# A written-out tensor engine and a new order of work in a linear-attention stage

### What is the reference?

```python
y = xp[:, 0:Tv] * w_dw[:, 0] + xp[:, 1:Tv + 1] * w_dw[:, 1] + xp[:, 2:Tv + 2] * w_dw[:, 2]
x = x + jnp.einsum('btd,ed->bte', y, w_pw)
qkv = jnp.einsum('btd,ed->bte', x, w_qkv)          # 16 heads of 8
q_phi, k_phi = elu(rope(q)) + 1.0, elu(rope(k)) + 1.0
num = jnp.einsum('bthd,bthdm->bthm', q_phi, jnp.cumsum(k_phi[..., :, None] * v[..., None, :], axis=1))
denom = jnp.sum(q_phi * jnp.cumsum(k_phi, axis=1), axis=-1, keepdims=True)
attn = num / (denom + 1e-06)
gate = jax.nn.sigmoid(jnp.einsum('btd,ed->bte', delta, w_gate) + b_gate)
x = x + gate * jnp.einsum('btd,ed->bte', attn, w_o)
h = layernorm(x) * ln_g + ln_b                     # then the logits of a mixture of experts
```

### What was edited?

PE's steps are all written out, where the other engines keep their loop (`stages_written_out`). On PE each score burst is cut at its tiles; the denominators stand between the two tiles of the first burst, the transposes of x2 between those of the second. `weigh` takes all its waits at its start, then the carried products (three in the first half, four in the second), then the four blocks. The transposed reciprocals move behind the second weighing, and the transposes of z ahead of the projection of q; each of the two now waits for the other's reader of bank 7. On DVE the first rotation goes ahead of the masked chunks; the addition of epsilon stands alone ahead of the masks; `close` goes ahead of the reciprocal, `stats2` ahead of the feature map of k, `residual2` ahead of the second masks; `divide` of the batch stands at the end of the step in place of the middle of the next one. On POOL the inverse deviation of `c_` goes ahead of the last mask of the second half, and `differences` behind both. On ACT `normalise2` goes ahead of the copy of x1, `copy_rdT` behind it, and the second `exps` behind the copies of v. The core of the diff:

```diff
+        def stages_written_out(steps):
+            def batch(b):
+                return b if 0 <= b < BATCHES else None
+            for s in range(BATCHES + 3):
+                steps(batch(s - 2), s % 2, batch(s), batch(s - 1), batch(s - 3))
...  (POOL, steps)
                 if b is not None:
-                    add_chunks(b, 5, 7)
+                    add_chunks(b, 3, 7)
+                    keep_x1(b, u)
+                if c_ is not None:
+                    inverse_deviation(c_, ln2_stats, mv2, ve2, ve2_done, rstd2, rstd2_ready, shift2, shift2_ready, z_ready, negated2)
+                if b is not None:
+                    mask_last(b, 1)
                 if f is not None:
                     differences(f, u, c_)
-                if b is not None:
-                    keep_x1(b, u)
-                    mask_last(b, 1)
-                if c_ is not None:
-                    inverse_deviation(c_, ln2_stats, mv2, ve2, ve2_done, rstd2, rstd2_ready, shift2, shift2_ready, z_ready, negated2)
-                if f is not None:
                     weigh_keys(f, u)
...  (PE; scores now ends with score_tile(b, u, p, 2 * p))
+            def score_tile(b, u, p, t):
+                for g in range(4):
+                    at = (t % 2 * 4 + g) * HALF
...
             def weigh(b, u, p):
+                pe.wait_ge(state_ready, STATES * b + (2 if p == 0 else STATES))
+                pe.wait_ge(am_ready, 6 * b + 3 * p + 3)
+                pe.wait_ge(last_ready, PAIRS * b + p + 1)
                 if p == 0:
                     pe.wait_ge(den_step, 2 * b + 1)
+                for k in range(4 * p + (p == 0), 4 * p + 4):
+                    t, half = k // 2, k % 2
+                    cols = slice(t * P + half * HALF, t * P + half * HALF + HALF)
+                    nc.tensor.matmul(PS[:, 5 + half, t * HALF:t * HALF + HALF], state[:, (k - 1) % 2, (k - 1) // 2, :],
+                                     qphi[:, u, cols], start=(k == 2), stop=False, skip_group_check=True)
                 for j in range(4):
-                    if p == 0 and j in (1, 2):
-                        pe.wait_ge(state_ready, STATES * b + j)
-                    if j == 3:
-                        pe.wait_ge(last_ready, PAIRS * b + p + 1)
-                    else:
-                        pe.wait_ge(am_ready, 6 * b + 3 * p + j + 1)
-                    if p:
-                        carried_over(4 + j)
...
-            def turn_spread(b):
+            def turn_spread(b, closing):
                 pe.wait_ge(spread_ready, b + 1)
-                after_previous(pe, x2_step, b, 2)
+                if closing is not None:
+                    pe.wait_ge(z_ready, closing + 1)
...
-            def turn_x2(b, next_spread):
-                if next_spread is not None:
-                    pe.wait_ge(rdT_ready, next_spread + 1)
+            def turn_x2(b):
...
-            def turn_z(b):
+            def turn_z(b, weighed):
                 pe.wait_ge(z_ready, b + 1)
+                if weighed is not None:
+                    pe.wait_ge(rdT_ready, weighed + 1)
...  (PE, steps)
                     scores(b, u, 0, f)
                     denominators(b)
+                    score_tile(b, u, 0, 1)
...
-                    turn_spread(b)
                     scores(b, u, 1, f)
                 if c_ is not None:
-                    turn_x2(c_, b)
+                    turn_x2(c_)
+                if b is not None:
+                    score_tile(b, u, 1, 3)
                 if n is not None:
                     pointwise(n)
                 if b is not None:
                     weigh(b, u, 1)
+                    turn_spread(b, c_)
                 if f is not None:
                     turn_k(f, 1 - u)
+                if c_ is not None:
+                    turn_z(c_, b)
                 if n is not None:
                     project(n, u, "q", 0)
-                if c_ is not None:
-                    turn_z(c_)
...
-            stages(pe, steps)
+            stages_written_out(steps)
...  (ACT, steps: where things stand now)
                 if n is not None:
                     copy_xnT(n)
                 if b is not None:
-                    copy_rdT(b)
                     raw_scores(b, 1)
+                if c_ is not None:
+                    normalise2(c_)
                 if n is not None:
                     copy_x1(n, u)
+                if b is not None:
+                    copy_rdT(b)
...
+            def read_denominators(b):
+                dve.wait_ge(den_psum, b + 1)
+                after_previous(dve, spread_ready, b)
+                nc.vector.tensor_scalar(den[:, 0, :], PS[:, 6, DEN:DEN + CT * HEADS], 1e-6, None, ALU.add).then_inc(den_step, 1)
...  (DVE, steps)
                     stats(n)
+                if f is not None:
+                    rotate(f, 0)
                 if b is not None:
                     mask_chunks(b)
                 if f is not None:
-                    rotate(f, 0)
-                if c_ is not None:
-                    divide(c_)
-                if f is not None:
                     rotate(f, 1)
                 if b is not None:
+                    read_denominators(b)
                     mask_scores(b, 0)
                 if f is not None:
                     phi(f, 1 - u, 0, qphi)
+                if c_ is not None:
+                    close(c_)
                 if b is not None:
                     invert(b)
                 if c_ is not None:
-                    close(c_)
+                    stats2(c_)
                 if f is not None:
                     phi(f, 1 - u, 1, kphi)
+                if c_ is not None:
+                    residual2(c_)
                 if b is not None:
                     mask_scores(b, 1)
-                if c_ is not None:
-                    stats2(c_)
-                    residual2(c_)
                 if f is not None:
                     prefix(f, 1 - u)
+                if b is not None:
+                    divide(b)
```

More of the change, by code:

```diff
@@ L393, in steps @@
                     inverse_deviation(n, ln1_stats, mv, ve, ve1_done, rstd, rstd1_ready, shift, shift1_ready, xn_ready, negated)
-                if b is not None:
-                    add_chunks(b, 1, 3)
                 if f is not None:
@@ L398, in steps @@
                 if b is not None:
-                    add_chunks(b, 3, 5)
+                    add_chunks(b, 1, 3)
                     mask_last(b, 0)
@@ L477, in scores @@
                     pe.wait_ge(k_stacked, COPIES * (b + 1))
[L478 to L488, removed]
+                score_tile(b, u, p, 2 * p)
+            def score_tile(b, u, p, t):
+                for g in range(4):
+                    at = (t % 2 * 4 + g) * HALF
+                    for j in range(4):
+                        rows = slice(32 * j, 32 * j + HD)
+                        for half in range(2):
+                            cols = slice(t * P + half * HALF, t * P + half * HALF + HALF)
+                            mm = nc.tensor.matmul(PS[half * HALF:half * HALF + HALF, 1 + j, at:at + HALF],
+                                                  kr[rows, u, g, cols], qr[rows, u, g, cols], start=True, stop=True)
+                        if t % 2 and g == 3:
+                            mm.then_inc(scores_psum, 1)
             def weigh(b, u, p):
@@ L498, in carried_over @@
                                             start=False, stop=False, skip_group_check=True)
+                pe.wait_ge(state_ready, STATES * b + (2 if p == 0 else STATES))
+                pe.wait_ge(am_ready, 6 * b + 3 * p + 3)
+                pe.wait_ge(last_ready, PAIRS * b + p + 1)
                 if p == 0:
                     pe.wait_ge(den_step, 2 * b + 1)
-                else:
-                    pe.wait_ge(state_ready, STATES * b + STATES)
-                for j in range(4):
-                    if p == 0 and j in (1, 2):
-                        pe.wait_ge(state_ready, STATES * b + j)
-                    if j == 3:
-                        pe.wait_ge(last_ready, PAIRS * b + p + 1)
-                    else:
-                        pe.wait_ge(am_ready, 6 * b + 3 * p + j + 1)
-                    if p:
-                        carried_over(4 + j)
[L513 to L516, removed]
+                for k in range(4 * p + (p == 0), 4 * p + 4):
+                    t, half = k // 2, k % 2
+                    cols = slice(t * P + half * HALF, t * P + half * HALF + HALF)
+                    nc.tensor.matmul(PS[:, 5 + half, t * HALF:t * HALF + HALF], state[:, (k - 1) % 2, (k - 1) // 2, :],
+                                     qphi[:, u, cols], start=(k == 2), stop=False, skip_group_check=True)
+                for j in range(4):
                     for t in (2 * p, 2 * p + 1):
@@ L523, in weigh @@
                                                       vm[rows, u, t, j, 32 * g:32 * g + 32], am[rows, j, at:at + HALF],
```

(6 more changed lines are left out.)

3 lines of the change are left out of this document (removed).

### What did one profiled run look like?

The page is one execution under the profiler, slowest core; times in us unless marked ns, Lnnn a source line. Parts: engine busy times, 40 slices in busy tenths (PEclk is TensorE's granted clock), DMA queues, the critical chain, the costliest instruction groups (busy, mean ns, idle before and its releaser), DMA issues. The chain is left out here.

```text
span 1568.3 us, 41515 instructions
## 1 busy us (share of the span) xinstructions
PE 1316.0 (84%) x14564; PEld 1030.6 (66%) x14564; DVE 948.5 (60%) x3214; ACT 840.0 (54%) x1735; POOL 744.2 (47%) x971
## 2 busy tenths in 40 slices
PE   3889889988888689999999993787598888829998
PEld 1566556656666467877778783676376666619997
DVE  3565565556455278889898986566365665631222
ACT  2244434344343288888888882554265555615554
POOL 3455455545454113353534445233656666434666
PEclk8779787788787599999999996899699899959999
DMA  1101001100101032212122221675311111149782
GB/s 62 34 26 40 23 23 34 32 23 26 32 24 43 15 87 41 65 41 60 42 59 57 46 67 49 173 198 164 93 32 47 46 49 45 44 139 332 263 263 85
DMA packets 70910, 118.59 MB, mean 76 GB/s; under 512 B 9746, under 2 KB 36635, under 8 KB 70768
## 3 DMA queue, kind: packets, MB, share of 16 engines
q1 hardware_dynamic: 58736, 93.46, 20.3%
q0 software_dynamic: 9856, 21.52, 4.4%
q10 hardware_dynamic: 2176, 1.61, 0.3%
HBM read 79.31 MB, written 29.88 MB: 70 GB/s over the span
## 5 line engine op out<-in xcount | busy, mean ns | idle before, releaser
L1191 DVE TENSOR_TENSOR m_Sl<-m_S,m_Sh 128x512 fp32r<-128x512 f32 x256 | 191.8, 758 | 37.9 <-ACT m_S L1108 34.8
L1103 ACT ACTIVATE m_Sh<-PS,W 128x512 fp32r<-128x512 f32 x256 | 177.2, 692 | 60.5 <-PE PS L1028 46.4
L1108 ACT ACTIVATE m_S<-PS,W 128x512 f32<-128x512 f32 x256 | 175.6, 686 | 2.2 <-DVE m_Sl L1191 1.5
L1491 POOL DMA_INDIRECT rows<-r_row,r_posi x128 | 140.8, 1100 | 36.3 <-issue 36.1
L1725 PEld LDWEIGHTS PS<-f_wt,f_hid 128*128 128x128 f32 x960 | 120.6, 193 | 4.4
L795 DVE TENSOR_TENSOR am<-PS,C 128x512 f32<-128x512 f32 x96 | 60.5, 685 | 103.2 <-PE PS L485 103.0
L1026 PE MATMUL PS<-m_HH,m_w1h 128*128 128x512 f32 x256 | 107.4, 419 | 16.9 <-ACT m_S L1108 11.4
L1714 PE MATMUL PS<-f_xT,f_wt 128*128 128x256 f32 x480 | 121.1, 390 | 0.0
L1725 PE MATMUL PS<-f_wt,f_hid 128*128 128x128 f32 x960 | 120.8, 276 | 0.0
L997 POOL TENSOR_TENSOR m_oe<-m_oe 128x512 f32<-128x512 f32 x48 | 68.3, 1422 | 85.5 <-DVE m_oe L1172 85.0
L1040 PE MATMUL PS<-m_Sh,m_w2h 128*128 128x512 f32 x256 | 100.1, 391 | 1.3 <-DVE m_oe L1172 1.3
(11 more groups left out here) (237 smaller groups left out, 3295.6 us busy)
## 6 DMA issues: line engine op xcount, KB each, us to landing
f_wt<-wr SPq DMA_DIRECT2D x40, 578.0 KB
f_row<-rows SPq DMA_DIRECT2D x40, 260.0 KB
f_wt<-wr SPq DMA_DIRECT2D x40, 256.0 KB, 2.8
m_gb<-gates SPq DMA_DIRECT2D x8, 1024.0 KB, 7.8
m_raw<-gates SPq DMA_DIRECT2D x8, 1024.0 KB, 7.8
f_row<-rows SPq DMA_DIRECT2D x40, 132.0 KB, 2.1
mid<-f_res SPq DMA_DIRECT2D x20, 256.0 KB, 3.3
X<-x SPq DMA_DIRECT2D x16, 256.0 KB, 2.8
```

What stands on the lines that cost most here:

```text
L1103: nc.scalar.activation(Sh[:, n % 4, :], PS[:, n % 3, :], ACT.Silu, bias=w("b1")[:, n:n + 1]).then_inc(sh_ready, 1)
L1108: nc.scalar.activation(S[:, n % 3, :], PS[:, n % 3, :], ACT.Silu, bias=w("b1")[:, n:n + 1]).then_inc(s_ready, 1)
L1191: nc.vector.tensor_tensor(Sl[:, n % 4, :], S[:, n % 3, :], Sh[:, n % 4, :].bitcast(F32), ALU.subtract).then_inc(sl_ready, 1)
L1491: nc.gpsimd.indirect_dma_start(out=self.rows, out_offset=bass.IndirectOffsetOnAxis(ap=self.posi[:, u, t:t + 1], axis=0), in_=self.row[:, u ...
```

### What were the times without the change?

| | |
|---|---|
| median of 3 runs | 1567.05 us (1549.7, 1567.05, 1570.04) |
| the profiled execution | 1570.14 us, span 1568.3 us |
| mean granted clock of TensorE | 0.877 |
| PE, DVE, ACT, POOL busy over the span | 84%, 60%, 54%, 47% |
| the stage `attention_front` | from about 8 to 551 us |
| its steps, gate product to gate product | 14 in 74.36 to 501.10 us |

### Faster or slower?

Run time went down by 2.5%.

The changed kernel takes 1522.71 us (median of 10 runs, 1515.56 to 1533.21) where the kernel before takes 1562.86 (10 runs, 1549.70 to 1570.04); the ratio is 0.9745, 95% interval 0.9709 to 0.9781. The profiled execution took 1526.03 us, 44.1 us less in its span than that of before. The fourteen steps, from the first gate product (73.11 us) to the fifteenth (460.21 us), take 387.10 us, 27.65 a step instead of 30.48: 39.6 of the 44.1 us. The last product of the stage stands at 505.2 instead of 545.0 us.

A forecast was written before the change was run, and what follows sets the result against it. PE was taken as busiest in `attention_front`, 87% busy, held back by waits, loop jumps and half-level clock. Terms 8.9 + 27 + 17 = 53 us off 1570.1 gave 1517 us, own range 1500 to 1536, overall range 1482 to 1566.

The forecast's parts named there:

- (1): PE's steps written out: idle time at the five loop jumps goes, 8.9 us, bounds 0 and 15.5.
- (6): PE's granted clock: a third of the 3.7 us a step lost beyond full clock comes back, 1.2 a step, 17 us.
- Rival D: Split score bursts, but instructions come no faster; 6.6 us at most, inside the jump term's bounds; no chance of its own.
- (2): Carried-state products gathered ahead of the weighing blocks, seven pairs for eight: 2.7 to 1.9 us, PE content 22.4 to 21.6.
- (3): PE waits that go: first weighing on DVE's epsilon addition, and ACT's two scalings before the logits.
- (4): New PE waits: about 2.0 us before every second weighing (some 1.1 otherwise), 0.3 at z's transposes; PE's loop 23.9 us.
- (5): Path from x2's transposes round DVE, SP and PE: 24.2 us a full-clock step, 1.9 under 26.12, 27 us in fourteen.
- The sign I named: DVE's statistics of x would wait 1 us or more for the load in every step.
- my sign of a wrong frame: A queue thought idle waits long: ACT's `normalise2`, now ahead of the copy of x1, or DVE's `divide`.
- Rivals A and B: A: new waits feed the clock's falls, 1555 us, chance 0.29; B: PE mostly at half clock, some 1623 us, 0.12.

The follow-up runs named there:

- old order written out: Kernel before with PE's steps written out and nothing else changed; ratio 0.9870 to the kernel before.
- carried products interleaved: Changed kernel with the seven carried products one by one in front of their weighing blocks again, instead of gathered; ratio 0.9772 to the kernel before.
- masks first: Changed kernel with the second half's masks ahead of the second normalisation on POOL and DVE; ratio 0.9739 to the kernel before.
- x ahead: Changed kernel with SP loading x one step ahead of its use, SP's steps written out; ratio 0.9634 to the kernel before.
- x2 ahead: Changed kernel with the transposes of x2 ahead of the whole second score burst, that burst uncut; ratio 0.9618 to the kernel before.
- all three edits: Changed kernel with x2's transposes ahead of the whole second burst, second-half masks before the second normalisation, x loaded one step ahead; ratio 0.9598 to the kernel before.
- masks first with x ahead: Changed kernel with second-half masks ahead of the second normalisation and SP loading x one step ahead; ratio 0.9597 to the kernel before.
- new order: Changed kernel with PE's steps in the loop again (five jumps back), all else as changed; ratio 0.9867 to the kernel before.

### Why was the prediction right or wrong?

The forecast of 1517 us against 1522.7 is right in direction and size, and several of its terms are not.

(1) The jumps: the idle time was right (8.9 us, 9.7 come back), the price of a jump was mis-sized, 20 us instead of 9, because I booked the clock that falls at a pause under (6). The sentence that late instructions inside the bursts stay as they are failed: 8.7 us inside bursts and blocks became 24.4. With the old order written out they are 5.0, with the carried products interleaved 13.6, so it is the order that makes them. Rival D let the instructions come no faster, and priced that at 6.6 us at most.

(2) The gathered products: 0.8 us a step was taken as time and is not; interleaved they cost 4 us or nothing, since the late instructions change with them.

(3) The waits that go went: at epsilon all of it, at z 18.0 to 4.1 us, at the logits 5.9 to 0.4.

(4) The wait at the second weighing came, ended by POOL's mask as foreseen, but in eight of the fourteen steps and not in every one; at full clock it is 1.26 us, where I took 2.0 and gave 1.1 as the other case. POOL's inverse deviation took 2.1 us there. As a price it was nothing that the runs can tell: taking it away (masks first) changes the time by -1 us.

(5) The path round DVE and SP: its first part held, x 10.9 us after the transposes of x2, as in the sum, the chunks after 15.3 where the sum has 15.6. Its part on PE did not. From the first score product (268.33) to the end of the next transposes of x2 (280.2) it is 11.8 us where the sum has 8.6, with 1.2 of late instructions and 3.4 at the half level in it. No step of the changed kernel ran wholly at the full level, so the 24.2 us cannot be read off it; its shortest from gate product to gate product (from 157.66) took 25.0, of which 3.4 were at the half level. Masks first and x ahead, which leave PE's order as it is and take something off its waits, do have steps at the full level, 25.1 to 25.6 and 25.7 to 26.2 us as the step is cut; the shortest of each:

```profile
350.29:375.35 25.06, 22.64 (x600) 16.55 (x599) 16.94 (x41) 12.58 (x28) 15.04 (x22) 1.00 0.11 35
```

```profile
233.45:259.13 25.68, 22.31 (x599) 16.35 (x598) 17.62 (x42) 12.57 (x28) 15.76 (x23) 1.00 0.11 34
```

So the 1.9 us a step, 27 us of the sum, is the term that came out too large: against 26.12 us before, even the shortest of these gain 0.4 and 1.1 us. Only x2 ahead (23.9 us) and all three edits (23.6) have steps of 24 us at the full level. That the path binds is shown in part: x ahead, masks first with x ahead and x2 ahead shorten it and have steps 0.5, 0.9 and 1.3 us shorter, 7, 13 and 18 us over the fourteen, while taking PE's wait away alone gave nothing; x2 ahead brings the masks of the second half forward as well. The sign I named, a wait of DVE for x of 1 us or more in every step, did not come: seven waits in twelve steps, 0.9 us on average. `divide`, which I had over about 1 us before x lands, waits 58 us for the reciprocals in the stretch and ends later than x comes in five of the twelve; a long wait there was my sign of a wrong frame.

(6) The clock: 17 us were put down. PE is busy for 31.2 us less. Of that the gathering, by the interleaved kernel, is between 7.0 us (15.6 less the 8.6 that can be the clock) and 15.6, so some 16 to 24 are the clock. The granted clock of 0.89 is what the prediction asked for (0.85 or more). Rivals A and B are out: the half level fell from 154 to 89 us, with each of the two new waits there in about half of the steps.

The sum of the terms was 53 us; 39.6 came in the steps and 44.1 in the whole span, and the median fell by 40.2. The missing part is of the size of the late instructions, 15.7 us more inside bursts and blocks than before (24.4 instead of 8.7), which no term of the sum had. That the forecast still lies within 6 us is partly luck: it was counted from the profiled execution of 1570.1 us, which stands 7.2 above the median of the ten runs.

Open: that the pauses are fetches is read from their spacing and from the instruction packets, and was not tested by taking instructions away; why the same later stages differ by up to 15 us between groups of runs was not looked into.

### What carries over to other kernels?

Where a step is closed by a path that leaves the busiest engine and comes back, removing one of that engine's waits can give nothing (masks first: -1 us) until the path itself is cut; follow it through the queue of transfers, where a load stood behind eight copies, 5.3 us in all. A pause of the tensor engine is to be priced with the clock after it: a jump of 2 us cost some 4 us here. Bursts of small products consumed instructions faster than they came (127 products in 3 us, then a pause of about 1), and packing them more densely gave part of its gain back there; such a loss belongs into the sum as a term of its own.

### What did the runs show of the hardware that was not expected?

Late instructions stand 126 to 128 products or a multiple of that apart, whatever the work between them is, each ends 1.2 to 1.5 us after a packet of 16 KiB of instructions has landed, and they cost 24 us of the changed kernel's 387 us of steps in straight code without any jump. Each jump of PE's loop of two steps left 1.2 to 2.2 us of pause; in the new order the clock fell at each of the five and stayed at the half level for 10.2 us. The loop as a whole cost 19 us in the new order and 20 in the old.
